# du rows in PSUM, the whole C product and the softplus product on GpSimd, the third convolution block on TensorE

## The chip, the cores and the metric

One core of a Trainium2 chip runs the whole program. The metric is the device time of one execution in microseconds. PE is TensorE, DVE is VectorE, ACT is ScalarE, POOL is GpSimd, SP is SyncE, whose queue issues most DMAs.

## What is computed

Images are cut into patches, projected and normalised (64 tokens for each of 16 images), joined by 77 text tokens each, and given a layer normalisation. Two Mamba blocks (forward and backward along the 141 tokens) then read that input, and their outputs are added. At last eight experts with two chosen for each token are applied. The kernel's middle, and all that the change touches, is the Mamba block:

```python
u, z = jnp.split(jnp.einsum('bld,ed->ble', x, in_w), 2, axis=-1)
u = silu(causal_depthwise_conv4(u) + conv_b)          # 384 channels
dt, Bm, Cm = jnp.split(jnp.einsum('bld,ed->ble', u, xproj_w), [12, 28], axis=-1)
delta = softplus(jnp.einsum('blr,dr->bld', dt, dt_w) + dt_b)
dA = exp(delta * A)                                   # 16 states
dBu = delta * Bm * u
h = dA_t * h + dBu_t                                  # scan over the tokens
y = einsum('bdn,bn->bd', h, C_t) + u * Dskip
y = (y * silu(z)) @ out_w.T
```

## The kernel before

The 16 images are worked on in four groups of four (GB), each in two directions: eight iterations `it`. An iteration has twelve steps k: four images times three blocks (MD) of 128 channels. In a step a tile of 128 channels x 16 states x 141 tokens (2256 columns) is made. Each engine has its own queue of instructions in the order of the code, and semaphores couple them.

**DVE** (`group`, line 1145) runs in step k: `scan` (line 1093; decay times state plus drive, along the tokens), `finish` (line 1123; the finished y of an image times silu(z)) after scans 1, 4, 7 and 10, `softplus_add` (line 1112) and `mult_b` (line 1082, the B product of step k + 1: a du row, repeated for 16 states, times B, written to the PSUM tile `inc`), then `add_out` (line 1131, the output projection is added to h) in steps 3 and 5, the three taps of the third convolution block (`conv`, line 1062) in step 2, `softplus_mult` (line 1117) in step 9, and `mult_c` (line 1105) for the last 2 of 16 states.

**POOL** (`mult_c`, line 1410) multiplies the scanned states 0 to 13 (1974 columns) by C, after DVE's share. **PE** adds the 16 states up with the identity, with D times u in front (`sum_states`, line 750); in step k it does the sum for state k - 2. Around these sums stand the inputs of the next iteration (`early_inputs`, line 807, `late_inputs`, line 824): projections of u (`proj_u`, line 682), convolution blocks 0 and 1 as products with diagonal matrices (line 698), `xproj`, `dt_proj`, projections of z, and for the previous iteration the output projection in two parts (`out_proj`, line 738). All of these write the same PSUM tile `pg`, so each waits until its forerunner has been read.

**ACT** makes the decays (`decay`, line 493, 16 exponentials a step; decay k waits for scan k - 2), and after decay k the copies out of `pg` (`early_steps`, line 506, `late_steps`, line 520), among them `conv_taps` (line 434, the diagonal matrices). SiLU, Exp and Ln each need another table loaded.

The scan of step k waits for decay k, for its B product and for the sum of step k - 3, whose buffer X it reuses. The finish product of image b waits for the sums of its three steps, and the next image's sums wait for it, since both use the PSUM tile `py`. SP loads B and C rows for an image, spread over all partitions, in two buffers (`load_chunk`, line 310).

## Time and profile before

| | us |
|---|---|
| median of 3 runs | 1229.4 (1225.34 to 1230.72) |
| the profiled execution | 1224.97 |
| its span | 1222.9 |
| busy: DVE | 1021.6 (84%) |
| busy: PE | 1014.3 (83%) |
| busy: ACT | 779.6 (64%) |
| busy: POOL | 565.0 (46%) |
| scans, first start to last start | 91.0 to 926.5 |

All times of a timeline are counted from the start of the span. The shares are means over unlike stages: the embedding and the layer normalisation up to 91 us, the eight iterations up to some 931 us, and the router and the experts behind them. An iteration is read from the start of one scan of step 0 to the next.

### The profile page before, as it was taken

What the parts mean: (1) busy time and instruction counts of PE and PEld (TensorE: products, weight loads), DVE (VectorE), ACT (ScalarE), POOL (GpSimd) and SP (SyncE); (2) the same over time, 40 slices, a digit from 0 to 9 for tenths busy, and PEclk for the clock granted to TensorE, in tenths of its full rate; (3) what the DMA queues carried; (4) which work ended last, traced back from release to release, by engine and by line L of the source; (5) the groups of instructions that cost most, each with busy time, mean ns of one, the idle gap of its engine ahead of it and who ended that gap; (6) DMA issues with size and microseconds to landing.
All of it is one profiled execution on the core that took longest, in us unless ns stands there. A gap on an engine that the chain in (4) does not pass through costs nothing. (4 is left out here: it accounts for less than half of the span.)

```text
span 1222.9 us, 18513 instructions
## 1 busy us (share of the span) xinstructions
PE 1014.3 (83%) x6422; PEld 915.5 (75%) x6422; DVE 1021.6 (84%) x1024; ACT 779.6 (64%) x2092; POOL 565.0 (46%) x192
## 2 busy tenths in 40 slices
PE   3978779898897979788897798965899449999997
PEld 2856668777776867787786787855788339999996
DVE  2668999999999999999999999899975665665563
ACT  0377998798869869787977986875461103333332
POOL 1003555455445454545545545444542056666664
PEclk8967899999988999999899899887888659999999
DMA  8240332223322223222233222330341912223232
GB/s 196 62 158 1 108 123 77 76 83 108 116 79 76 77 84 137 88 76 79 77 99 131 76 77 76 104 117 31 128 127 31 290 36 41 40 39 42 43 40 26
DMA packets 40454, 106.21 MB, mean 87 GB/s; under 512 B 10413, under 2 KB 27583, under 8 KB 32190
## 3 DMA queue, kind: packets, MB, share of 16 engines
q1 hardware_dynamic: 30718, 95.60, 24.3%
q0 software_dynamic: 9520, 9.61, 5.5%
q8 instruction: 42, 0.69, 0.2%
q14 instruction: 30, 0.25, 0.1%
q10 hardware_dynamic: 144, 0.07, 0.0%
HBM read 96.01 MB, written 8.44 MB: 85 GB/s over the span
## 5 line engine op out<-in xcount | busy, mean ns | idle before, releaser
L1417 POOL TENSOR_TENSOR work<-work 128x1974 f32<-128x1974 f32 x96 | 417.6, 4351 | 511.4 <-DVE work L1110 511.4
L502 ACT ACTIVATE work<-acts,negA 128x140 f32<-128x140 f32 x1536 | 474.0, 399 | 31.9 <-DVE work L1103 31.7
L1103 DVE TENSOR_TENSOR_SCAN work<-work,px 128x2256 f32<-128x2256 f32 x96 | 465.2, 4846 | 13.9 <-ACT work L502 11.7
L764 PE MATMUL px<-work,ident 128*128 128x141 f32 x2672 | 372.2, 300 | 6.1 <-POOL work L1417 6.0
L764 PEld LDWEIGHTS px<-work,ident 128*128 128x128 f32 x2672 | 364.2, 206 | 8.5 <-POOL work L1417 8.0
L1090 DVE TENSOR_TENSOR px<-acts,work 128x2256 f32<-128x2256 f32 x96 | 241.0, 2511 | 2.9
L677 PE MATMUL pg<-xT,work 96*128 (+1 forms) x360 | 105.8, 441 | 25.8 <-ACT acts L459 14.7
L1401 POOL DMA_INDIRECT out<-acts,xp_w x43 | 88.5, 2058 | 75.4 <-DMA out<-acts,xp_w 65.1
L677 PEld LDWEIGHTS pg<-xT,work 96*128 96x128 f32 x360 | 70.7, 206 | 46.9 <-issue 30.8
L757 PE MATMUL px<-acts,diagD 128*128 128x141 f32 x192 | 49.0, 341 | 68.0 <-DVE acts L1128 68.0
L631 ACT ACTIVATE acts<-pg,acts 128x128 f32<-128x128 f32 x132 | 38.9, 365 | 103.1 <-PE pg L954 103.1
L757 PEld LDWEIGHTS px<-acts,diagD 128*128 128x128 f32 x192 | 36.8, 215 | 87.2 <-DVE acts L1128 76.1
L945 PE MATMUL px<-acts 128*128 128x192 f32 x516 | 93.0, 330 | 0.0
L945 PEld LDWEIGHTS px<-acts 128*128 128x128 f32 x516 | 81.7, 190 | 3.2 <-ACT acts L631 0.3
L631 ACT ACTIVATE acts<-px,acts 128x128 f32<-128x128 f32 x126 | 37.1, 365 | 65.8 <-PE px L954 65.8
L761 PE MATMUL px<-work,ident 128*128 128x141 f32 x400 | 76.0, 321 | 0.0
L1321 DVE COPY acts<-work 96x1536 f32 x43 | 41.1, 956 | 39.8 <-DVE acts L1346 38.5
L710 PE MATMUL pg<-upad,diag_conv 128*128 128x282 f32 x240 | 62.2, 412 | 5.4 <-ACT upad L422 5.4
L761 PEld LDWEIGHTS px<-work,ident 128*128 128x128 f32 x400 | 66.2, 224 | 0.0
L954 PE MATMUL pg<-acts 96*128 96x128 f32 x528 | 65.2, 282 | 0.5 <-DVE acts L1337 0.5
L954 PEld LDWEIGHTS pg<-acts 96*128 96x128 f32 x528 | 64.2, 198 | 0.9 <-DVE acts L1337 0.9
L710 PEld LDWEIGHTS pg<-upad,diag_conv 128*128 128x128 f32 x240 | 45.6, 194 | 20.0 <-ACT upad L422 4.7
(165 smaller groups left out, 1097.0 us busy)
## 6 DMA issues: line engine op xcount, KB each, us to landing
work<-bc_rows SPq DMA_DIRECT2D x64, 1128.0 KB, 8.4
work<-in_W2b SPq DMA_DIRECT2D x8, 579.0 KB, 10.3
work<-in_W1T SPq DMA_DIRECT2D x8, 576.0 KB, 9.7
work<-in_patches SPq DMA_DIRECT2D x1, 2304.0 KB, 23.2
out<-h SPq DMA_DIRECT2D x1, 1440.0 KB
normalised<-acts SPq DMA_DIRECT2D x2, 480.0 KB
work<-in_patches SPq DMA_DIRECT2D x1, 768.0 KB, 8.0
work<-in_b SPq DMA_DIRECT2D x8, 96.0 KB, 11.0
```

The source lines that it names most:

```text
L502: last = nc.scalar.activation(rows[:, n, t0:t1], delta[:, s, m, b * L + t0:b * L + t1], ACT.Exp, scale=negA[:, d, m, n:n + 1])
L677: last = nc.tensor.matmul(dst[:, half, 0:HG], in_w[0:KD, d, c, 128 * m:128 * (m + 1)], xT[0:KD, c, bass.ds(g * GT + half * HG, HG)], start ...
L710: last = nc.tensor.matmul(dst[:, half, 0:HG], diag_conv[:, m, k, :], upad[:, m, 2 * half:2 * half + 2, o:o + L], start=(k == 0), stop=(k = ...
L757: nc.tensor.matmul(dst, diagD[:, d, m, :], us[:, d, m, b * L:(b + 1) * L], start=(m == 0), stop=False, skip_group_check=True)
L761: nc.tensor.matmul(dst, ident[:, :], X[:, k % 3, n * L:(n + 1) * L], start=False, stop=False, skip_group_check=True)
L764: end = nc.tensor.matmul(dst, ident[:, :], X[:, k % 3, n * L:(n + 1) * L], start=False, stop=(n == cm - 1), skip_group_check=True)
L945: last = nc.tensor.matmul(px[:, 2 + s % 2, 0:D], mid[:, s % 2, f, :], w2[s % 2][:, D * f:D * (f + 1)], start=(f == 0), stop=(f == FM - 1))
L954: last = nc.tensor.matmul(pair[s % 2][:, 2 * f // FM, ST * (f % (FM // 2)):ST * (f % (FM // 2) + 1)], w1[s % 2][0:KD, c, 128 * f:128 * (f ...
L1090: nc.vector.tensor_tensor(by_state(inc), du[:, s, m, b * L:(b + 1) * L].unsqueeze(1).to_broadcast([128, NS, L]), by_state(bc[:, b % 2, 0, ...
L1103: nc.vector.tensor_tensor_scan(x, dec, add, 0.0, ALU.mult, ALU.add).then_inc(scan_d, 1)
L1401: pool.indirect_dma_start(out, bass.IndirectOffsetOnAxis(to_now[:, s:s + 1], 0), ye[:, s], None, compute_op=ALU.add).then_inc(ye_st[s], 16)
L1417: nc.gpsimd.tensor_tensor(x, x, bc[:, b % 2, 1, 0:o], ALU.mult).then_inc(hc_pool, 1)
```

## The change

The B product reads its du row from PSUM. `copy_drive` copies the rows of two steps at a time (282 columns) behind the columns of `inc` in bank 4, in every odd step and ahead of step 0 of the next iteration. POOL multiplies all 16 states by C, right after the scan, except in the very last step, and it takes the softplus product ahead of its C product of step 9; in the last iteration it waits in step 2 for a normalisation on DVE. The third convolution block goes from DVE (and its first tap from ACT) to PE, with two sets of diagonal matrices used in turn. The order of the inputs changes on PE and on ACT: inputs "ahead" stand before the sum of a step, those "behind" after it. The first part of the output projection moves to step 0, its addition to h directly behind scan 0, and the first projection of u waits for that addition; the second part moves to step 2. The softplus sum moves from step 9 to step 8.

```diff
-CM = 14
+CM = NS
...
-CP = 2
+CP = MD
...
+        drive = px[:, 4, CW - 4 * 512:CW - 4 * 512 + 2 * L].rearrange("p (s t) -> p s t", s=2)
...
+        def place(k):
+
+            return k % 2 if k // 2 % 3 != 1 else 1 - k % 2
+
...
             def copy_u(it, m, src=pg):
 
                 act.wait_ge(u_mm, MD * it + m + 1)
-                if m < CP:
-                    need(act, conv_mm, CP * (it - 1) + m + 1)
-                else:
-                    need(act, conv_d, it)
+                need(act, conv_mm, CP * (it - 1) + m + 1)
                 nc.scalar.activation(upad[:, m, :, 3:3 + L].rearrange("p (a b) t -> p a b t", a=2),
                                      src[:, :, 0:HG].rearrange("p a (b t) -> p a b t", b=2), ACT.Copy).then_inc(u_cp, 1)
 
-            def first_tap(it, s, d):
-
-                m, o = CP, 0 if d == 0 else 6
+            def conv_taps(it, d, m):
+
+                need(act, conv_mm, CP * (it - 1) + m + 1 if m < 2 else CP * it + m - 1)
+                if CP > 2 and m == 0:
+                    need(act, conv_mm, CP * it)
+                for k in range(4):
+                    last = nc.scalar.activation(diag_conv[:, m % 2, k, :], ident[:, :], ACT.Copy, scale=conv_w[:, d, m, k:k + 1])
+                last.then_inc(taps_rdy, 1)
+
+            def copy_conv(it, s, d, m, src=pg):
+
+                act.wait_ge(conv_mm, CP * it + m + 1)
                 need(act, du_d, it - 1)
-                need(act, dA_rdy, KI * (it - 1))
-                act.wait_ge(u_cp, MD * (it + 1))
-                nc.scalar.activation(delta[:, s, m, :].rearrange("p (b t) -> p b t", b=GB), upad[:, m, :, o:o + L], ACT.Identity,
-                                     bias=chan[:, d, 0, m:m + 1], scale=conv_w[:, d, m, 0:1]).then_inc(tap_act, 1)
-
-            def conv_taps(it, d):
-
-                need(act, conv_mm, CP * it)
-                for m in range(CP):
-                    for k in range(4):
-                        last = nc.scalar.activation(diag_conv[:, m, k, :], ident[:, :], ACT.Copy, scale=conv_w[:, d, m, k:k + 1])
-                last.then_inc(taps_rdy, 1)
-
-            def copy_conv(it, s, d, m, src=pg):
-
-                act.wait_ge(conv_mm, CP * it + m + 1)
                 nc.scalar.activation(halves(delta[:, s, m, :]), src[:, :, 0:HG], ACT.Identity, bias=chan[:, d, 0, m:m + 1]).then_inc(c_cp, 1)
 
...
-            def early_steps(it, k, e):
-
-                if k == 0:
+            def copies_behind(it, k, e):
+
+                if k == 1:
                     copy_u(it + 1, 0)
-                    conv_taps(it + 1, e)
-                if k == 1:
-                    copy_u(it + 1, 1)
+                if k == 2:
                     copy_u(it + 1, 2)
-                    first_tap(it + 1, e, e)
+                if k == 4:
+                    copy_conv(it + 1, e, e, 2)
+                if k == 6:
+                    copy_dt(it + 1, e, e, 0)
+                if k == 7:
+                    copy_dt(it + 1, e, e, 2)
+                if k == 8:
+                    copy_z(it + 1, e, 0)
+                if k == 9:
+                    copy_z(it + 1, e, 1)
+
+            def copies_ahead(it, k, e):
+
+                if k < 2:
+                    if k == 1:
+                        copy_u(it + 1, 1)
+                    conv_taps(it + 1, e, k)
                 if k == 2:
                     copy_conv(it + 1, e, e, 0)
+                    conv_taps(it + 1, e, 2)
                 if k == 3:
                     copy_conv(it + 1, e, e, 1)
-
-            def late_steps(it, k, e):
-
+                if k == 4:
+                    silu_u(it + 1, e)
                 if k == 5:
-                    silu_u(it + 1, e)
+                    copy_dbl(it + 1)
                 if k == 6:
-                    copy_dbl(it + 1)
+                    copy_dt(it + 1, e, e, 1)
                 if k == 7:
-                    copy_dt(it + 1, e, e, 0)
-                    copy_dt(it + 1, e, e, 1)
+                    softplus_exp(it + 1, e)
                 if k == 8:
-                    copy_dt(it + 1, e, e, 2)
-                    softplus_exp(it + 1, e)
+                    softplus_ln(it + 1, e)
                 if k == 9:
-                    softplus_ln(it + 1, e)
-                    copy_z(it + 1, e, 0)
-                if k == 10:
-                    copy_z(it + 1, e, 1)
+                    copy_z(it + 1, e, 2)
                 if k == 11:
-                    copy_z(it + 1, e, 2)
                     silu_z(it + 1, e)
 
...
-            def proj_u(g, d, m):
+            def proj_u(g, d, m, prev):
                 it = 2 * g + d
-                if m == 0:
+                if m > 0:
+                    pe.wait_ge(u_cp, MD * it + m)
+                elif prev:
+                    pe.wait_ge(h_add, 2 * it - 3)
+                else:
                     pe.wait_ge(z_cp, MD * it)
-                else:
-                    pe.wait_ge(u_cp, MD * it + m)
                 in_proj(g, d, m, pg).then_inc(u_mm, 1)
...
-            def conv(it, d, m, dst=pg):
-
+            def conv(it, d, m, dst=pg, prev=False):
+
+                pe.wait_ge(taps_rdy, CP * it + m + 1)
                 if m == 0:
-                    pe.wait_ge(taps_rdy, it + 1)
                     pe.wait_ge(u_cp, MD * it + (2 if begins(it) else 3))
-                elif begins(it):
+                elif m == 1 and begins(it):
                     pe.wait_ge(u_cp, 3)
+                elif m == 1 and prev:
+                    pe.wait_ge(h_add, 2 * (it - 1))
                 else:
-                    pe.wait_ge(c_cp, CP * it + m)
+                    pe.wait_ge(c_cp, CP * it + (m - 1 if begins(it) else m))
                 for half in range(2):
                     for k in range(4):
                         o = k if d == 0 else 6 - k
-                        last = nc.tensor.matmul(dst[:, half, 0:HG], diag_conv[:, m, k, :],
+                        last = nc.tensor.matmul(dst[:, half, 0:HG], diag_conv[:, m % 2, k, :],
                                                 upad[:, m, 2 * half:2 * half + 2, o:o + L], start=(k == 0), stop=(k == 3))
                 last.then_inc(conv_mm, 1)
...
-                pe.wait_ge(hc_vec, KI * it + k + 1)
+                if cm < NS:
+                    pe.wait_ge(hc_vec, 1)
...
-            def early_inputs(it, n, e, k, late, prev):
-
-                if k == 0 and not late:
-                    proj_u(*n, 0)
-                if k == 0 and late:
-                    proj_u(*n, 1)
-                if k == 1 and late:
-                    proj_u(*n, 2)
-                if k in (1, 2) and late:
-                    conv(it + 1, e, k - 1)
-                if prev and k == 3 and late:
-                    pe.wait_ge(c_cp, CP * (it + 2))
+            def inputs_ahead(it, n, e, k, prev):
+
+                if prev and k == 0:
+                    pe.wait_ge(z_cp, MD * (it + 1))
                     out_proj(it - 1, e, 0)
-                if prev and k == 4 and late:
-                    pe.wait_ge(h_add, 2 * it - 1)
+                if k == 1:
+                    proj_u(*n, 1, prev)
+                if k in (2, 3):
+                    conv(it + 1, e, k - 2, prev=prev)
+                if k == 5:
+                    xproj(*n)
+                if k == 6:
+                    dt_proj(*n, 1)
+                if k == 9:
+                    proj_z(*n, 2)
+
+            def inputs_behind(it, n, e, k, prev):
+
+                if k in (0, 1):
+                    proj_u(*n, 2 * k, prev)
+                if prev and k == 2:
+                    pe.wait_ge(c_cp, CP * (it + 1) + 1)
                     out_proj(it - 1, e, 1)
-
-            def late_inputs(n, k, late):
-
-                if k == 5 and late:
-                    xproj(*n)
-                if k == 6 and late:
-                    dt_proj(*n, 0)
-                if k == 7 and not late:
-                    dt_proj(*n, 1)
-                if k == 7 and late:
-                    dt_proj(*n, 2)
-                if k >= 8 and k < 11 and late:
-                    proj_z(*n, k - 8)
+                if k == 3:
+                    conv(it + 1, e, 2)
+                if k in (5, 6):
+                    dt_proj(*n, 2 * (k - 5))
+                if k in (7, 8):
+                    proj_z(*n, k - 7)
 
...
-            def conv(it, s, d):
-
-                m = CP
-                dve.wait_ge(tap_act, it + 1)
-                dst = delta[:, s, m, :].rearrange("p (b t) -> p b t", b=GB)
-                for k in range(1, 4):
-                    o = k if d == 0 else 6 - k
-                    if k > 1:
-                        dve.wait_ge(tap_d, 2 * it + k - 1)
-                    nc.vector.scalar_tensor_tensor(dst, upad[:, m, :, o:o + L], conv_w[:, d, m, k:k + 1], dst, ALU.mult, ALU.add)\
-                        .then_inc(conv_d if k == 3 else tap_d, 1)
-
             by_state = lambda x: x.rearrange("p (n t) -> p n t", n=NS)
 
             def zero_column(it, d, k):
@@ -1079,15 +1075,22 @@
                 need(dve, scan_d, KI * it + k - 1)
                 nc.vector.memset(by_state(dA[:, k, :])[:, :, t0:t0 + 1], 0.0).then_inc(zero_col, 1)
 
-            def mult_b(it, s, k):
-
-                b, m = k // MD, k % MD
+            def copy_drive(it, s, k):
+
                 if k == 0:
                     dve.wait_ge(du_d, it + 1)
+                need(dve, dbu_d, KI * it + k)
+                x0, x1 = sorted(GB * (i % MD) + i // MD for i in (k, k + 1))
+                nc.vector.tensor_copy(drive, du[:, s].rearrange("p m (b t) -> p (m b) t", b=GB)[:, x0:x1 + 1:x1 - x0, :]).then_inc(drive_cp, 1)
+
+            def mult_b(it, s, k):
+
+                b, m = k // MD, k % MD
+                dve.wait_ge(drive_cp, KI // 2 * it + k // 2 + 1)
                 if m == 0:
                     dve.wait_ge(bc_ld[b % 2], 64 * it + 32 * (b // 2) + 32)
                 need(dve, scan_d, KI * it + k)
-                nc.vector.tensor_tensor(by_state(inc), du[:, s, m, b * L:(b + 1) * L].unsqueeze(1).to_broadcast([128, NS, L]),
+                nc.vector.tensor_tensor(by_state(inc), drive[:, place(k), :].unsqueeze(1).to_broadcast([128, NS, L]),
                                         by_state(bc[:, b % 2, 0, :]), ALU.mult).then_inc(dbu_d, 1)
 
...
-            def softplus_mult(it, s):
-
-                dve.wait_ge(delta_d, it + 1)
-                dve.wait_ge(us_rdy, it + 1)
-                nc.vector.tensor_tensor(du[:, s], delta[:, s], us[:, s], ALU.mult).then_inc(du_d, 1)
...
-                        if prev and more and k == 5:
-                            add_out(g - 1 if d == 0 else g, it - 1, 1)
+                        if prev and more and k == 0:
+                            add_out(g - 1 if d == 0 else g, it - 1, 0)
                         if not more and k in (3, 4):
                             add_out(g, it - 1, k - 3)
                         if not more and k == 0:
@@ -1165,22 +1162,20 @@
                             reciprocal_root(5, TP, 0, 3 * GTILES)
                             dve.wait_ge(dA_rdy, KI * it)
                             normalise_xa(0, 3 * GTILES)
-                        if more and k == 9:
+                        if more and k == 8:
                             softplus_add(it + 1, e)
                         if more and k == KI - 1:
                             zero_column(it + 1, e, 0)
+                            copy_drive(it + 1, e, 0)
                             mult_b(it + 1, e, 0)
                         elif k + 1 < KI:
+                            if k % 2 == 1:
+                                copy_drive(it, d, k + 1)
                             mult_b(it, d, k + 1)
-                        if more and k == 2:
-                            conv(it + 1, e, e)
-                        if prev and more and k == 3:
-                            add_out(g - 1 if d == 0 else g, it - 1, 0)
-                        if more and k == 9:
-                            softplus_mult(it + 1, e)
-                        mult_c(it, k, not more)
-
-            conv(0, 0, 0)
...
                 b, o = k // MD, by_pool(it, k, last) * L
                 if k % MD == 0:
                     pool.wait_ge(bc_ld[b % 2], 64 * it + 32 * (b // 2) + 32)
-                pool.wait_ge(hc_vec, KI * it + k + 1)
+                if last and k == KI - 1:
+                    pool.wait_ge(hc_vec, 1)
+                pool.wait_ge(scan_d, KI * it + k + 1)
                 x = X[:, k % 3, 0:o]
                 nc.gpsimd.tensor_tensor(x, x, bc[:, b % 2, 1, 0:o], ALU.mult).then_inc(hc_pool, 1)
 
+            def softplus_mult(it, s):
+
+                pool.wait_ge(us_rdy, it + 1)
+                pool.wait_ge(delta_d, it + 1)
+                nc.gpsimd.tensor_tensor(du[:, s], delta[:, s], us[:, s], ALU.mult).then_inc(du_d, 1)
+
             def group(g, last):
                 for d in range(2):
+                    it, more = 2 * g + d, d == 0 or not last
                     for k in range(KI):
+                        if more and k == 9:
+                            softplus_mult(it + 1, 1 - d)
+                        if not more and k == 2:
+                            pool.wait_ge(xa_rdy, 3 * GTILES)
                         mult_c(2 * g + d, k, last and d == 1)
```

## Rows read from the trace of the kernel before

**Rows 1.** Stretch: its us; busy PE, PEld, DVE, ACT, POOL; clock, DMA, GB/s.

```profile
193.80:297.00 103.20, 89.51 (x562) 79.76 (x561) 101.82 (x51) 86.16 (x229) 53.79 (x13) 0.95 0.28 91
```

**Rows 2.** Who waited for whom on DVE, 85 to 935 us: total, times, longest.

```profile
DVE acts L1128 <- PE px L764: 19.4, 6, 5.5
DVE work L1103 <- ACT work L502: 11.7, 8, 3.4
```

**Rows 3.** Groups by line: out<-in, count, busy us, mean ns, idle before and releaser.

```profile
L1103 DVE TENSOR_TENSOR_SCAN work<-work,px 128x2256 f32<-128x2256 f32 x96 | 465.2, 4846 | 13.9 <-ACT work L502 11.7 <-PE px L764 2.2
L1417 POOL TENSOR_TENSOR work<-work 128x1974 f32<-128x1974 f32 x96 | 417.6, 4351 | 511.4 <-DVE work L1110 511.4
...
L1090 DVE TENSOR_TENSOR px<-acts,work 128x2256 f32<-128x2256 f32 x96 | 241.0, 2511 | 2.9
...
L1110 DVE TENSOR_TENSOR work<-work 128x282 f32<-128x282 f32 x96 | 43.8, 456 | 0.0
L1321 DVE COPY acts<-work 96x1536 f32 x43 | 41.1, 956 | 39.8 <-DVE acts L1346 38.5 <-issue 1.3
...
L1071 DVE SCALAR_TENSOR_TENSOR acts<-upad,conv_w,acts 128x564 f32<-128x564 f32 x24 | 19.3, 804 | 0.6
...
L1121 DVE TENSOR_TENSOR acts<-acts 128x1692 f32<-128x1692 f32 x8 | 15.3, 1915 | 0.0
L1115 DVE SCALAR_TENSOR_TENSOR acts<-acts 128x1692 f32<-128x1692 f32 x8 | 15.2, 1897 | 0.0
```

**Rows 4.** DVE's timeline, 400 to 462 us: start, us, line, operation.

```profile
400.42 4.85 DVE L1103 TENSOR_TENSOR_SCAN work<-work,px 128x2256 f32<-128x2256 f32 x1
...
434.66 0.94 DVE L1137 TENSOR_TENSOR h<-h,pg 94x768 f32 x1
...
440.65 0.57 DVE L1128 TENSOR_TENSOR acts<-px,acts 128x423 f32<-128x423 f32 x1
441.14 2.50 DVE L1090 TENSOR_TENSOR px<-acts,work 128x2256 f32<-128x2256 f32 x1
...
451.90 4.85 DVE L1103 TENSOR_TENSOR_SCAN work<-work,px 128x2256 f32<-128x2256 f32 x1
456.78 2.52 DVE L1090 TENSOR_TENSOR px<-acts,work 128x2256 f32<-128x2256 f32 x1
459.21 0.45 DVE L1110 TENSOR_TENSOR work<-work 128x282 f32<-128x282 f32 x1
```

**Rows 5.** PE's timeline, 402 to 483 us (two records are one matmul).

```profile
402.69 2.06 PE L677 MATMUL pg<-xT,work 96*128 x8
...
419.51 3.97 PE L710 MATMUL pg<-upad,diag_conv 128*128 128x282 f32 x16
...
431.32 0.40 PE L757 MATMUL px<-acts,diagD 128*128 128x141 f32 x2
...
435.65 2.19 PE L745 MATMUL pg<-out_w,acts 128*94 128x192 f32 x12
...
479.50 3.21 PE L677 MATMUL pg<-xT,work 96*128 x8 [2.06 <-ACT acts L459]
```

**Rows 6.** ACT's timeline, 406 to 507 us.

```profile
406.49 0.62 ACT L422 ACTIVATE upad<-pg 128x564 f32<-128x564 f32 x1
...
412.24 4.93 ACT L502 ACTIVATE work<-acts,negA 128x140 f32<-128x140 f32 x16
...
423.51 0.73 ACT L445 ACTIVATE acts<-pg,chan 128x564 f32<-128x564 f32 x1 [0.89 <-PE pg L710]
...
437.95 1.28 ACT L452 ACT_TABLE_LOAD   x1 [0.77 <-PE pg L745]
439.24 1.61 ACT L452 ACTIVATE acts<-acts 128x1692 f32<-128x1692 f32 x1
...
503.76 2.44 ACT L439 ACTIVATE diag_conv<-ident,conv_w 128x128 f32<-128x128 f32 x8
```

More of the change, by code:

```diff
@@ L562, in group @@
                             continue
-                        early_steps(it, k, e)
-                        if begins(it) and k == 4:
+                        copies_behind(it, k, e)
+                        copies_ahead(it, k, e)
+                        if begins(it) and k == 3:
                             silu_z(0, 0)
-                        late_steps(it, k, e)
             def copy_xa(n):
@@ L589, in _ @@
             act.wait_ge(ld_w[0], 16 * 7)
-            conv_taps(0, 0)
+            conv_taps(0, 0, 0)
+            conv_taps(0, 0, 1)
             root(3, 128, NT - ET + 2, ET - 2)
@@ L866, in inputs @@
                             return
-                        early_inputs(it, n, e, k, late, prev)
-                        late_inputs(n, k, late)
+                        if late:
+                            inputs_behind(it, n, e, k, prev)
+                        else:
+                            inputs_ahead(it, n, e, k, prev)
                     for k in range(KI):
@@ L1171, in group @@
                             zero_column(it + 1, e, 0)
+                            copy_drive(it + 1, e, 0)
                             mult_b(it + 1, e, 0)
                         elif k + 1 < KI:
+                            if k % 2 == 1:
+                                copy_drive(it, d, k + 1)
                             mult_b(it, d, k + 1)
-                        if more and k == 2:
-                            conv(it + 1, e, e)
-                        if prev and more and k == 3:
-                            add_out(g - 1 if d == 0 else g, it - 1, 0)
-                        if more and k == 9:
-                            softplus_mult(it + 1, e)
-                        mult_c(it, k, not more)
-            conv(0, 0, 0)
+                        if prev and more and k == 2:
+                            add_out(g - 1 if d == 0 else g, it - 1, 1)
+                        if not more and k == KI - 1:
+                            mult_c(it, k, True)
             dve.wait_ge(emb_h[1], 16 * 5)
@@ L1194, in _ @@
             softplus_add(0, 0)
+            dve.wait_ge(delta_d, 1)
+            dve.wait_ge(us_rdy, 1)
             zero_column(0, 0, 0)
-            softplus_mult(0, 0)
+            nc.vector.tensor_tensor(du[:, 0], delta[:, 0], us[:, 0], ALU.mult).then_inc(du_d, 1)
+            copy_drive(0, 0, 0)
             mult_b(0, 0, 0)
```

17 lines of the change are left out of this document (7 added, 10 removed).

## Prediction

> **What bounds the kernel now.** I read the granted clock and the shares of the page first, then busy time by stretch, then who waited for whom on DVE, then the groups of instructions, then the timelines of single engines over one iteration. The kernel's middle is eight iterations (four groups of four images, two directions), each of twelve steps k. In the six regular ones, which run from the scan at 193.8 us to that at 813.3 us, an iteration takes 103.2 us. In the first of them DVE is busy for 102 us, PE for 90, ACT for 86 and POOL for 54 [rows 1]; the others differ by 3 us at most. In the loop DVE waits 31 us for PE ahead of finish products and for ACT's decays ahead of scans, up to 5.5 at once [rows 2]; over a third of it lies in the last iteration, and a regular one waits some 1 to 4 us. So DVE sets the end, but PE has only 13 us of room, and its work lies unevenly: that decides this case.
>
> **DVE, part by part.** Durations are from [rows 3] and the distances between starts from [rows 4]. A plain step is a scan (4.88 us to the start of the B product), the B product (2.43 to the next start) and DVE's share of the C product (0.45, of which some 0.4 counts): 7.78 from the scan at 451.90 to the next.
> - The C product leaves DVE: minus 0.4 in each of 12 steps. But the scan then stands right behind the B product that it needs, without 0.1 us of overlap: a step is 4.88 + 2.52 + 0.05 = 7.45. This is 3.6 per iteration.
> - The three taps of the third convolution block: minus 3 x 0.8 = 2.4. The softplus product: minus 1.85.
> - New are six copies of two du rows (282 columns) into PSUM. No row has such a copy. The nearest rows are DVE's 282-column product, 0.46, and the 1536-column copy, 0.96, which is 0.62 ns a column and would give 0.2 to 0.3. I take 0.45, less 0.1 of overlap: 2.1 per iteration, and keep 0.25 as the lower end.
> - The B product with du from PSUM: no row has both an input and the output in PSUM. The finish product reads PSUM (423 columns, 0.57) and costs 1.36 ns a column with its fixed part; the 282-column product from SBUF costs 1.6. I take no change, with 0.3 us on either side.
>
> An unhindered iteration of the new DVE is 12 x 7.45 + 2.1 + four finish products (4 x 0.38) + two additions to h (0.87 + 0.44) + the softplus sum (1.7) + memsets (0.2) = 96.2 us, 7.0 less than now.
>
> Of the copy rows show only what is above. The Trainium skill (VectorE: DVE Perf Modes, "Why PSUM operands drop a tier") says that an fp32 operation with a PSUM operand runs one element a cycle; the 0.62 ns of the copy inside SBUF would then not carry over. That would uphold 0.45; otherwise an iteration would be about 1 us shorter.
>
> **POOL.** It multiplies 16 states, not 14: 4.35 x 2256 / 1974 = 4.98 us [rows 3], and starts at the end of the scan, not 2.9 us later. It gets the softplus product (1692 columns, 3.73 by the same scale). 12 x 4.98 + 3.7 = 63.5 of at least 96: hidden. What queues behind the softplus product is the C product of state 9; it ends some 15.7 us after scan 8, before the sum that needs it, since that waits for the finish product after scan 10. SP's queue loses one wait and nothing is late there.
>
> **PE and ACT.** A sum over the states costs PE 4.3 us, a u or z projection 2.06, a convolution block 3.97, the second part of the output projection 2.19 [rows 5]. ACT: 0.65 for a copy of u, 0.73 for one of the convolution, 1.22 for the four taps of one block, 4.93 for a decay, 1.28 for a table load, 1.61 for a SiLU [rows 6]. The third block adds 4.0 to PE in each iteration, and it stands in front of the sum over state 2. More weighty is where the first projection goes. Now u0 is done long before scan 0 ends. After, u0 needs the first addition to h (they share pg), and that stands behind scan 0 on DVE. So from there PE has u0, u1, sum 11, u2, conv 0, sum 0, output part 1, conv 1, sum 1, conv 2 and sum 2 before DVE may do the finish product behind scan 4: 3 x 2.06 + 3 x 3.97 + 2.19 + 4 x 4.3 = 37.5 us. Now it is u1 to sum 2, from 402.7 to 435.65: 33 us, begun 2.6 us before scan 0 ends and done 30.4 after it [rows 4, 5]. Unhindered, the new DVE would want that finish product 32 us after scan 0 (four steps of 7.45, both additions, one finish product and one or two du copies). It can't have it before 1 + 37.5 = 38.5.
>
> **The walk.** Times from the end of scan 0, each the later of what it waits for. The first addition ends at 0.95. u0 runs 1.0 to 4.2: PE has idled over 3 us, and after 2.06 us idle the same projection took 3.21 instead of 2.06 [rows 5]. ACT copies it to 4.9; u1 5.0 to 7.1; sum 11 to 11.4. DVE had wanted the finish product at 8.3 and gets it at 11.5: 3.2 lost, with two du copies, the B product and scan 2 queued behind. Scan 2 starts at 15.0. ACT meanwhile: copy, taps, decay 2 to 14.0, copy of u2 to 14.6. conv 0 14.7 to 18.7, copy 19.4, taps 20.6, decay 3 to 25.5. PE: sum 0 to 23.0, output part 1 to 25.2; DVE's second addition waits for it, and scan 3 starts at 25.8 and not at 22.9: 2.9 lost. conv 1 (its pg comes free with that addition) to 29.8, copy 30.5, decay 4 to 35.5: scan 4 starts at 35.5, 2.0 late. sum 1 to 34.1, conv 2 to 38.1, sum 2 to 42.4: the finish product at 42.5, 2.1 late. ACT: copy of conv 2 to 38.9, table, SiLU, table, decay 5 to 48.0: scan 5 at 48.0, 2.6 late. Together 12.8 us. From scan 5 on I find no wait on DVE over 1 us: seven steps of 7.45, a scan, four du copies, two finish products, the softplus sum and a memset give 61.0. The iteration is 48.0 + 61.0 = 109.0, against 103.2: 5.8 longer.
>
> **Ends of the kernel.** Ahead of the loop the third convolution block comes between conv 1 and the projections on PE: 3.9 us, in place of DVE work that hid behind a wait. The first iteration has no addition to h, so u0 is not held, but conv 2 and ACT's taps delay steps 3 to 5: by the same walk plus 2, between minus 6 and plus 5. The last iteration gains some 2 us in its first steps; after them PE and ACT alternate in the router and set the pace, as now (the long waits of 5.5 in [rows 2]).
>
> **Sum.** 6 x 5.8 + 3.9 + 2 - 2 = 38.7. The profiled execution took 1224.97, 4.4 below the median 1229.4; the same step from the median gives 1268.
>
> **Rivals.**
> 1. DVE stays the bound (not slower). If the waits of the walk don't come, because ACT's decays and PE's sums run far enough ahead, an iteration is 96.2: 6 x -7.0, -6 for the first, +3.9 and -2 make -46: 1183. It decides in favour of this if PE has its eleven pieces of work done by 32 us after scan 0. For it: DVE is the busiest engine today. Against it: 37.5 us of PE work don't fit in there. Chance 0.13.
> 2. Only PE's own work counts, and the handing back and forth through pg is hidden: finish product at 38.5, scan 5 at 44.2 by ACT's chain, an iteration of 105.2: 6 x 2.0 + 3.9 = 16: 1245. Chance 0.12.
> 3. The clock falls in PE's new idle time. The projection of [rows 5] lost 1.15 after one idle of 2 us; if two or three such places lie on the walk, an iteration is some 3 us longer still: 1286. The granted clock is 0.95 of full now in such a stretch [rows 1], and at 479.50 the projection ran at something near the lower of its two levels, 1.2 GHz against 2.4. Chance 0.12.
> 4. DVE and POOL hold each other up. The rows show POOL's C product only beside a scan, which reads one operand from SBUF and one from PSUM; both keep their time within 1%. The new softplus sum, with two operands in SBUF, falls beside the C product of state 8. It waits for nothing and starts 0.1 us before the scan ends, so POOL would be the one to wait, 1.8 us, and that is hidden. The other way round DVE waits 5 us in seven iterations: 35 more, 1303. Chance 0.03. The Trainium skill (SBUF — State Buffer, "Who interferes with whom") says that a DVE instruction with two SBUF inputs contends with a GpSimd one that reads SBUF, and one with a single SBUF input does not; by it the B product from PSUM may lie beside POOL, and the softplus sum may not.
>
> **Numbers.** The forecast, 1268, has 0.60 (1250 to 1280). The range 1226 to 1292 takes in rivals 2 and 3 and leaves out 1 and 4 and the tails. A measurement tells about 0.5% from no change. Faster by more 0.13 (rival 1), within it 0.04 (the lower tail of rival 2), slower 0.83.
>
> **What would show it.** In a regular iteration after: DVE waits of 2 to 3 us for PE ahead of the finish product behind scan 1 and behind scan 4 and ahead of the second addition, and for ACT's decay ahead of scans 4 and 5; PE idle about 3 us ahead of u0; plain steps of 7.45 from scan 6 on; POOL's product at 4.98 and DVE's B product still at 2.5; an iteration of 109. Wrong would be the forecast if u0 starts before scan 0 ends, if the B product changes its time by over 0.3 us (some 3 us per iteration), or if the waits fall mostly on scans 6 to 11, where I see none.

## The result, and the profile after

The changed kernel takes 1302.8 us (median of 4 runs, 1300.8 to 1303.9) against 1227.4 for the kernel before in the same comparison: ratio 1.0614, with an interval of 1.0575 to 1.0653. Slower was forecast, at 1268; the time lies above the range, which ended at 1292.

The six regular iterations hold most of it. From the start of one scan of step 0 to the next:

| | before | after | forecast |
|---|---|---|---|
| start of the first scan, us | 91.0 | 90.1 | +3.9 |
| first iteration | 102.8 | 113.0 | +2 |
| regular iteration, mean of six | 103.2 | 115.0 | 109.0 |
| from the last iteration's first scan to the end of the span | 409.6 | 406.9 | -2 |
| span | 1222.9 | 1299.8 | |

Busy time in the first regular iteration after, with the columns of [rows 1]:

```profile
203.10:318.90 115.80, 98.18 (x565) 85.64 (x565) 95.64 (x39) 85.97 (x229) 64.97 (x14) 0.87 0.23 81
```

DVE is busy for 96 us of 116, against 102 of 103: it has less to do and waits more. The granted clock of PE has fallen from 0.95 to 0.87 and its busy time has grown by 9 us, of which the third convolution block explains 4. Who waited for whom on DVE, in the six regular iterations after (columns of [rows 2]):

```profile
DVE work L1106 <- ACT work L493: 53.8, 32, 2.9
DVE acts L1125 <- PE px L770: 42.1, 13, 6.8
DVE h L1134 <- PE pg L750: 11.8, 6, 2.4
```

These are 107.7 us, 18.0 an iteration; in the same six iterations before they were 13.7, or 2.3. The waits are what the change costs: without them an iteration would be 97.0 us now and 100.9 before. The groups of instructions after that answer to [rows 3]:

```profile
L1417 POOL TENSOR_TENSOR work<-work 128x2256 f32<-128x2256 f32 x96 | 485.6, 5059 | 494.6 <-DVE work L1106 475.9 <-DVE work L1113 9.7 <-DVE acts L1139 8.9
...
L1106 DVE TENSOR_TENSOR_SCAN work<-work,px 128x2256 f32<-128x2256 f32 x96 | 466.0, 4854 | 81.3 <-ACT work L493 73.5 <-PE px L770 1.7
...
L1093 DVE TENSOR_TENSOR px<-px,work 128x2256 f32<-128x2256 f32 x96 | 241.3, 2513 | 4.8 <-DVE px L1084 1.6
...
L1423 POOL TENSOR_TENSOR acts<-acts 128x1692 f32<-128x1692 f32 x7 | 26.4, 3768 | 0.0
...
L1084 DVE COPY px<-acts 128x282 f32<-128x282 f32 x48 | 21.1, 439 | 0.0
```

The C product of 16 states on POOL takes 5.06 in the mean (4.94 to 5.00 where nothing disturbs it), its softplus product 3.8. The B product takes 2.51 with its du row in PSUM, as it did from SBUF, and a copy of two du rows 0.44. The timeline of DVE in the first regular iteration after, behind scan 0, which ends at 207.96 (it answers to [rows 4]):

```profile
207.90 0.93 DVE L1134 TENSOR_TENSOR h<-h,pg 94x768 f32<-94x768 f32 x1
...
211.39 4.85 DVE L1106 TENSOR_TENSOR_SCAN work<-work,px 128x2256 f32<-128x2256 f32 x1
222.79 0.60 DVE L1125 TENSOR_TENSOR acts<-px,acts 128x423 f32<-128x423 f32 x1 [6.55 <-PE px L770]
...
226.43 4.85 DVE L1106 TENSOR_TENSOR_SCAN work<-work,px 128x2256 f32<-128x2256 f32 x1
...
235.61 0.55 DVE L1134 TENSOR_TENSOR h<-h,pg 94x384 f32<-94x384 f32 x1 [1.68 <-PE pg L750]
...
246.04 4.85 DVE L1106 TENSOR_TENSOR_SCAN work<-work,px 128x2256 f32<-128x2256 f32 x1 [1.91 <-ACT work L493]
...
258.31 4.85 DVE L1106 TENSOR_TENSOR_SCAN work<-work,px 128x2256 f32<-128x2256 f32 x1 [2.88 <-ACT work L493]
...
266.19 4.85 DVE L1106 TENSOR_TENSOR_SCAN work<-work,px 128x2256 f32<-128x2256 f32 x1
271.15 2.52 DVE L1093 TENSOR_TENSOR px<-px,work 128x2256 f32<-128x2256 f32 x1
273.80 4.85 DVE L1106 TENSOR_TENSOR_SCAN work<-work,px 128x2256 f32<-128x2256 f32 x1
...
303.11 4.85 DVE L1106 TENSOR_TENSOR_SCAN work<-work,px 128x2256 f32<-128x2256 f32 x1 [2.52 <-ACT work L493]
```

The waits of the forecast's walk are all there: 6.55 us ahead of the finish product behind scan 1, 1.68 ahead of the second addition, then decays ahead of scans 4 and 5. There are also waits that the walk did not have; the longest is 2.52 us, ahead of scan 10. PE in the same iteration (it answers to [rows 5]):

```profile
208.98 3.55 PE L678 MATMUL pg<-xT,work 96*128 96x282 f32 x8 [2.38 <-DVE h L1134]
213.35 4.10 PE L678 MATMUL pg<-xT,work 96*128 96x282 f32 x8 [0.82 <-ACT upad L421]
217.25 0.68 PE L762 MATMUL px<-acts,diagD 128*128 128x141 f32 x2
217.72 5.04 PE L770 MATMUL px<-work,ident 128*128 128x141 f32 x32
222.59 2.06 PE L678 MATMUL pg<-xT,work 96*128 96x282 f32 x8
...
293.41 4.10 PE L678 MATMUL pg<-xT,work 96*128 96x282 f32 x8 [7.07 <-ACT acts L450]
```

Here most of u0, all of u1 and the first part of the sum over state 11 run at the lower level of the clock: the mean granted clock is 0.58 of full over u0, 0.50 over u1 and up to 219.0 us, 0.74 from there to 220.5, and 1.00 after that. u0 starts 2.4 us after PE's last work and takes 3.55 us instead of 2.06, u1 4.10, the sum 5.5 instead of 4.3. The last row is the third projection of z: 7.07 us idle, then 4.10.

### The profile page after: what moved, and what is told of

It reads as the page before. It is cut to its first block and busy times, and to the rows that moved or that the text cites. A ratio compares the mean times of both kernels' runs of the same rounds, so it can differ in the third digit from the quotient of the medians.

```text
span 1299.8 us, 18804 instructions
## 1 busy us (share of the span) xinstructions
PE 1064.7 (82%) x6550; PEld 951.3 (73%) x6550; DVE 984.1 (76%) x946; ACT 788.1 (61%) x2124; POOL 657.1 (51%) x199
## 5 line engine op out<-in xcount | busy, mean ns | idle before, releaser
L1417 POOL TENSOR_TENSOR work<-work 128x2256 f32<-128x2256 f32 x96 | 485.6, 5059 | 494.6 <-DVE work L1106 475.9
L770 PE MATMUL px<-work,ident 128*128 128x141 f32 x3052 | 425.5, 301 | 2.3 <-POOL work L1417 2.3
L770 PEld LDWEIGHTS px<-work,ident 128*128 128x128 f32 x3052 | 419.4, 208 | 2.6 <-POOL work L1417 2.6
L1093 DVE TENSOR_TENSOR px<-px,work 128x2256 f32<-128x2256 f32 x96 | 241.3, 2513 | 4.8 <-DVE px L1084 1.6
L678 PE MATMUL pg<-xT,work 96*128 (+1 forms) x360 | 128.8, 515 | 79.8 <-ACT acts L450 49.5
L678 PEld LDWEIGHTS pg<-xT,work 96*128 96x128 f32 x360 | 83.2, 242 | 112.4 <-issue 90.5
L715 PE MATMUL pg<-upad,diag_conv 128*128 128x282 f32 x352 | 91.5, 413 | 15.0 <-ACT upad L421 10.3
L715 PEld LDWEIGHTS pg<-upad,diag_conv 128*128 128x128 f32 x352 | 66.7, 194 | 36.3 <-issue 11.8
L632 ACT ACTIVATE acts<-px,acts 128x128 f32<-128x128 f32 x126 | 37.2, 365 | 66.3 <-PE px L962 66.3
L1319 DVE COPY acts<-work 96x1536 f32 x43 | 41.1, 956 | 39.8 <-DVE acts L1344 38.5
L437 ACT ACTIVATE acts<-pg,chan 128x564 f32<-128x564 f32 x22 | 16.1, 730 | 74.5 <-PE pg L715 74.5
L962 PE MATMUL px<-acts 96*128 96x128 f32 x504 | 59.7, 275 | 0.0
## 6 DMA issues: line engine op xcount, KB each, us to landing
work<-in_W2b SPq DMA_DIRECT2D x8, 579.0 KB, 11.4
```

What stands on the lines that cost most here:

```text
L632: last = nc.scalar.activation(mid[:, s % 2, f, :], pair[s % 2][:, bank, ST * (f - fs[0]):ST * (f - fs[0] + 1)], ACT.Relu, bias=w2[s % 2][: ...
L678: last = nc.tensor.matmul(dst[:, half, 0:HG], in_w[0:KD, d, c, 128 * m:128 * (m + 1)], xT[0:KD, c, bass.ds(g * GT + half * HG, HG)], start ...
L715: last = nc.tensor.matmul(dst[:, half, 0:HG], diag_conv[:, m % 2, k, :], upad[:, m, 2 * half:2 * half + 2, o:o + L], start=(k == 0), stop= ...
L770: end = nc.tensor.matmul(dst, ident[:, :], X[:, k % 3, n * L:(n + 1) * L], start=False, stop=(n == cm - 1), skip_group_check=True)
L962: last = nc.tensor.matmul(pair[s % 2][:, 2 * f // FM, ST * (f % (FM // 2)):ST * (f % (FM // 2) + 1)], w1[s % 2][0:KD, c, 128 * f:128 * (f ...
L1093: nc.vector.tensor_tensor(by_state(inc), drive[:, place(k), :].unsqueeze(1).to_broadcast([128, NS, L]), by_state(bc[:, b % 2, 0, :]), ALU. ...
```

## The experiments

All times are medians beside runs of the kernel before on the same chip. "Iteration" is the mean of the six regular ones in the profiled execution.

**1. The first addition ahead of scan 0.** One statement moved on DVE:

```diff
                     for k in range(KI):
+                        if prev and more and k == 0:
+                            add_out(g - 1 if d == 0 else g, it - 1, 0)
                         scan(it, d, k)
...
-                        if prev and more and k == 0:
-                            add_out(g - 1 if d == 0 else g, it - 1, 0)
```

> The changed kernel with one line moved: the first addition to h stands ahead of scan 0 on DVE, not behind it. Theory (u0 is held by scan 0, and eleven pieces of PE work are held behind it): u0 starts some 4 us earlier, PE does not idle before it and its clock stays, the 15.2 us from scan 1 to scan 2 fall to 9 or 10, and the iteration from 115 to 107 to 110: 1262 to 1280. Rival (it is the third convolution block on PE, 4 us more work there, that sets the pace): u0 moves, but scans 3 to 5 come as late as now, iteration 113 or more, 1290 or more.

Measured: 1274.3, ratio 1.0389 (1.0352 to 1.0425), iteration 109.6. DVE and then PE in its second regular iteration:

```profile
314.23 0.94 DVE L1134 TENSOR_TENSOR h<-h,pg 94x768 f32 x1
315.09 4.84 DVE L1106 TENSOR_TENSOR_SCAN work<-work,px 128x2256 f32<-128x2256 f32 x1
...
322.66 4.85 DVE L1106 TENSOR_TENSOR_SCAN work<-work,px 128x2256 f32<-128x2256 f32 x1
```

```profile
317.82 2.06 PE L678 MATMUL pg<-xT,work 96*128 x8
320.71 2.14 PE L678 MATMUL pg<-xT,work 96*128 x8 [0.82 <-ACT upad L421]
```

u0 stands directly behind the sum over state 10, PE doesn't idle, and both projections run at the upper level. The step from scan 1 to scan 2 falls from 15.2 to 8.4 us in this iteration, and from 13.8 to 8.4 in the mean of the six. So holding u0 behind scan 0, with the clock that it costs, is worth 5.4 us in each iteration, and the whole kernel is 28 us shorter. The iteration came out inside the expected 107 to 110; the load theory alone is ruled out.

**2. The clock alone.** The changed kernel, with idle matmuls in PE's waits:

```diff
+            def keep_busy(n):
+                for _ in range(n):
+                    nc.tensor.matmul(px[:, 5, MD * L:512], ident[:, :], ident[:, 0:512 - MD * L], start=False, stop=False, skip_group_check=True)
...
             def proj_u(g, d, m, prev):
                 it = 2 * g + d
+                if prev and m < 2:
+                    keep_busy((14, 4)[m])
```

(likewise 20 ahead of the second `dt_proj` and 40 ahead of the third `proj_z`)

> The changed kernel with idle matmuls on PE (89 columns each, into unused columns of py's bank, nothing reads them) ahead of four waits: 14 ahead of u0, 4 ahead of u1, 20 ahead of dt1, 40 ahead of z2. Order and dependencies stay. Theory (the idle time ahead of these lowers the granted clock, and that is what I under-priced): u0 and u1 take 2.1 us each and not 3.6 and 4.1, sum 11 takes 4.3, z2 2.1; the finish product behind scan 1 comes 3 to 4.6 us earlier and scan 10 some 2 us; 6 x 5 to 6 us off, 1267 to 1275. Rival (order and waits alone set the pace, the clock follows from them and costs nothing): within 5 us of the changed kernel, 1298 to 1308.

Measured: 1288.9, ratio 1.0505 (1.0476 to 1.0534), iteration 112.2. PE from the idle matmuls ahead of u0 to sum 11:

```profile
320.99 3.25 PE L686 MATMUL px<-ident 128*128 128x89 f32 x28
324.08 2.10 PE L678 MATMUL pg<-xT,work 96*128 x8
326.01 1.02 PE L686 MATMUL px<-ident 128*128 128x89 f32 x8
327.00 2.14 PE L678 MATMUL pg<-xT,work 96*128 x8
328.98 0.41 PE L773 MATMUL px<-acts,diagD 128*128 128x141 f32 x2
329.22 4.03 PE L781 MATMUL px<-work,ident 128*128 128x141 f32 x32
```

u1 takes 2.14 and the sum 4.3. The wait of the finish product is 2.6 us shorter where it was longest (12.4 instead of 15.0 from scan 1 to scan 2), but the step from scan 2 to scan 3 gives back 0.5 and that from scan 9 to scan 10 another 0.2. The kernel gains 2.8 us an iteration and 14 in all: half of what I expected, and neither theory's number.

That is less than the clock costs, since the idle matmuls held up the work that they were to help. The addition that releases u0 ended at 321.88 here:

```profile
320.95 0.93 DVE L1145 TENSOR_TENSOR h<-h,pg 94x768 f32 x1
```

u0 starts 2.2 us later, directly behind the fourteen; in the first four regular iterations it is 2.0 to 2.5 us late in this way. In the last two it is only 0.3 and 0.7 us late. There the steps from scan 1 to scan 2 take 10.65 and 10.96 us and the iterations 111.0 and 111.1. The forty ahead of the third projection of z start it 3.1 us after the copy that it waits for, against 0.14 in the changed kernel, so this run tells nothing of the clock at that place. The changed kernel holds the same experiment by itself: in its fifth iteration PE idles only 0.35 us ahead of u0, and then

```profile
557.21 2.16 PE L678 MATMUL pg<-xT,work 96*128 x8 [0.35 <-DVE h L1134]
560.19 2.14 PE L678 MATMUL pg<-xT,work 96*128 x8 [0.82 <-ACT upad L421]
562.17 0.41 PE L762 MATMUL px<-acts,diagD 128*128 128x141 f32 x2
562.41 4.03 PE L770 MATMUL px<-work,ident 128*128 128x141 f32 x32
```

and the step from scan 1 to scan 2 takes 10.65 us there, not 15. That iteration takes 112.2 us, where the three before it take 116.0 in the mean. So where nothing else is held up, the clock costs about 4 to 5 us an iteration (112.2 and 111.0 against 116.0; an estimate, from three iterations in two executions). Experiment 1 has both, the clock and the hold, at 109.6; what it gains beyond that 112.2, some 2.7 us, is what the hold costs without the clock.

**3. The third projection of z behind the sum.** Experiment 1, and:

```diff
             def inputs_ahead(it, n, e, k, prev):
-                if k == 9:
-                    proj_z(*n, 2)
...
             def inputs_behind(it, n, e, k, prev):
-                if k in (7, 8):
+                if k in (7, 8, 9):
                     proj_z(*n, k - 7)
...
-                if k == 9:
+                if k == 10:
                     copy_z(it + 1, e, 2)
```

> add_first with one more move: the third projection of z stands behind the sum of step 9 on PE, not ahead of it, and its copy on ACT after decay 10, not after decay 9. Theory: in add_first ACT waits 4.3 us for z2 between decay 9 and decay 10, and the step from scan 9 to scan 10 takes 10.28 instead of 7.9; PE idles 7 us before z2 and runs it at the lower clock. With the move that step takes 7.9 to 8.3 and the iteration goes from 109.6 to 107: 1257 (1252 to 1264). Rival (decay 10 is then late for SiLU of z or the wait moves to scan 0 of the next iteration): 1270 or more.

Measured: 1260.2, ratio 1.0284 (1.0254 to 1.0314), iteration 107.2. The step from scan 9 to scan 10 went from 10.28 to 7.9 us, as expected. DVE's waits in its six regular iterations:

```profile
DVE work L1104 <- ACT work L493: 37.2, 24, 2.9
DVE h L1132 <- PE pg L750: 14.8, 10, 2.1
DVE acts L1123 <- PE px L770: 9.7, 7, 1.7
```

ACT's decays fell from 54.1 to 37.2. What is left, 10.3 us an iteration, lies on scans 3 to 5, on scans 8 and 9 and at the turn to the next iteration.

**4. PE's load with the third block.** Experiment 1, with one tap of that block instead of four:

```diff
+                taps = range(4) if m < 2 else range(1)
                 for half in range(2):
-                    for k in range(4):
+                    for k in taps:
```

> add_first with three of the four taps of the third convolution block left out on PE (1.0 us of PE instead of 4.0; the output is no longer the reference's). It shows what PE's load with that block is worth in the changed order. Theory (this load is the second cause: sum 2, the SiLU and decay 5 come late by it): the steps from scan 3 to scan 5, 9.7 and 12.3 in add_first, lose 3 us together, iteration 106.5, about 1256. Rival (only order and ACT's copies between decays count): less than 1 us an iteration, 1267 or more.

Measured: 1251.6 (one run), iteration 106.9. The step from scan 4 to scan 5 goes from 12.34 to 9.88; that from scan 3 to scan 4 stays at 9.7. The chain through conv 2, SiLU and decay 5 is real and worth 2.7 us an iteration for 3 us of PE. The wait ahead of scan 4 doesn't depend on this load; that it hangs on conv 1 and its copy alone is read from the order of the code and not tested.

**5. The move to POOL without the new order.** The kernel before with `copy_drive`, the C product of all states and the softplus product on POOL; order and convolution untouched:

```diff
-CM = 14
+CM = NS
...
+                            if k % 2 == 1:
+                                copy_drive(it, d, k + 1)
                             mult_b(it, d, k + 1)
...
-                        if more and k == 9:
-                            softplus_mult(it + 1, e)
-                        mult_c(it, k, not more)
...
                     for k in range(KI):
+                        if more and k == 10:
+                            softplus_mult(it + 1, 1 - d)
                         mult_c(2 * g + d, k, last and d == 1)
```

> The kernel before with two parts of the change alone: du rows in PSUM with the whole C product on POOL, and the softplus product on POOL (ahead of its C product of step 10). The convolution stays on DVE, the order of inputs and additions stays. Theory (the harm is all in the order and in PE's load, the move off DVE is a small gain): a plain step goes from 7.73 to 7.60, twelve of them gain 1.6 us and the six copies cost 1.7, so these cancel; the softplus product gives 1.8 in seven iterations: 1214 (1208 to 1221). Rival (POOL with 16 states and the softplus product, or the B product from PSUM, holds something up): 1227 or more.

Measured: 1224.3, ratio 0.999 (0.997 to 1.0009), iteration 103.1. No gain, and above the expected 1208 to 1221, though under the rival's 1227. The step from scan 2 to scan 3 takes 12.1 us instead of 10.15, by DVE's convolution taps (three instructions, 2.48 before):

```profile
213.78 2.52 DVE L1099 TENSOR_TENSOR px<-px,work 128x2256 f32<-128x2256 f32 x1
216.20 4.80 DVE L1073 SCALAR_TENSOR_TENSOR acts<-upad,conv_w,acts 128x564 f32<-128x564 f32 x3
220.92 4.85 DVE L1112 TENSOR_TENSOR_SCAN work<-work,px 128x2256 f32<-128x2256 f32 x1
```

**6. The taps ahead of POOL's product.** Experiment 5, and:

```diff
                         scan(it, d, k)
+                        if more and k == 2:
+                            conv(it + 1, e, e)
...
-                        if more and k == 2:
-                            conv(it + 1, e, e)
...
                     for k in range(KI):
+                        if more and k == 2:
+                            pool.wait_ge(conv_d, it + 2)
```

> The kernel before with du rows in PSUM, the whole C product and the softplus product on POOL (as in old_order_pool), and the three convolution taps on DVE moved from behind the B product of step 2 to right behind scan 2; POOL waits for them before its C product of step 2. In old_order_pool they took 4.80 us beside POOL's C product instead of 2.48, and the step from scan 2 to scan 3 went from 10.15 to 12.12. Theory (two SBUF operands on DVE wait for POOL): the taps take 2.4 again, that step falls to 10.0 and the six iterations to 101.1: 1212 (1207 to 1217). Rival (the taps are slowed by something else, or POOL's later start holds up the sums): 1221 or more.

Measured: 1218.2, ratio 0.9949 (0.9925 to 0.9973), iteration 102.0. A little over the expected range (1207 to 1217), and the only version that beats the kernel before, by 6 us. DVE:

```profile
310.10 4.85 DVE L1112 TENSOR_TENSOR_SCAN work<-work,px 128x2256 f32<-128x2256 f32 x1
314.87 2.46 DVE L1073 SCALAR_TENSOR_TENSOR acts<-upad,conv_w,acts 128x564 f32<-128x564 f32 x3
317.25 2.51 DVE L1099 TENSOR_TENSOR px<-px,work 128x2256 f32<-128x2256 f32 x1
```

The taps take 2.46 us again and the step 9.8. The iteration would be shorter still (99.7 in two of six), but in two the finish product behind scan 7 waits over 4 us for PE, whose sum over state 5 took 6.9 us instead of 4.3, much of it at the lower clock. Filling PE's idle time in this version, and in the kernel before, was not tried on the chip.

**7. Only the C product on POOL.** Experiment 5 with the softplus product left on DVE.

```diff
                     for k in range(KI):
-                        if more and k == 10:
-                            softplus_mult(it + 1, 1 - d)
                         mult_c(2 * g + d, k, last and d == 1)
```

> The kernel before with du rows in PSUM and the whole C product on POOL alone; the softplus product and the convolution stay on DVE. Theory (port): the softplus product on DVE, two SBUF operands, comes 4.3 us after scan 9's end, beside POOL's C product of state 9, which itself starts 1.8 late; it waits 1 to 3 us. Against old_order_pool the seven iterations get 1.8 + 1 to 3 us longer: 1244 to 1258. Rival (no contention, only the moved work counts): 1224 + 7 x 1.85 = 1237.

Measured: 1250.3, ratio 1.0192 (1.016 to 1.0225), iteration 107.2. DVE's softplus product takes 3.81 us instead of 1.9, and its start lies within POOL's product of state 9: it ends 1.8 us after that product. That one, too, is long; the softplus sum began on DVE 0.16 us ahead of it. DVE, then POOL:

```profile
389.56 3.81 DVE L1130 TENSOR_TENSOR acts<-acts 128x1692 f32<-128x1692 f32 x1
```

```profile
385.00 6.58 POOL L1433 TENSOR_TENSOR work<-work 128x2256 f32<-128x2256 f32 x1 [2.62 <-DVE work L1112]
```

**8. The B product from SBUF.** The changed kernel without `copy_drive`:

```diff
-                            if k % 2 == 1:
-                                copy_drive(it, d, k + 1)
...
-                nc.vector.tensor_tensor(by_state(inc), drive[:, place(k), :].unsqueeze(1).to_broadcast([128, NS, L]),
+                nc.vector.tensor_tensor(by_state(inc), du[:, s, m, b * L:(b + 1) * L].unsqueeze(1).to_broadcast([128, NS, L]),
```

> The changed kernel with the B product reading its du row from SBUF again and without the six copies per iteration. Theory (port: two SBUF operands on DVE beside a GpSimd operation): B product and C product start together at the end of a scan and one of them waits for the other; POOL's product goes from 4.98 to about 7.4 if DVE comes first, DVE's from 2.51 to about 7.5 if POOL does, which would be some 5 us in each step and up to 1700 in all. Rival (no contention, the copies are for nothing): 2.51 and 4.98 stay and the kernel is 8 to 12 us shorter than the changed one, about 1292.

Measured: 1466.4 (one run), iteration 137.7. DVE's B products, then POOL's C products, in two steps:

```profile
403.29 2.52 DVE L1094 TENSOR_TENSOR px<-acts,work 128x2256 f32<-128x2256 f32 x1
...
425.59 7.29 DVE L1094 TENSOR_TENSOR px<-acts,work 128x2256 f32<-128x2256 f32 x1
```

```profile
403.34 7.29 POOL L1414 TENSOR_TENSOR work<-work 128x2256 f32<-128x2256 f32 x1 [7.68 <-DVE work L1107]
...
425.57 4.95 POOL L1414 TENSOR_TENSOR work<-work 128x2256 f32<-128x2256 f32 x1 [7.41 <-DVE work L1107]
```

At 403.3 DVE began 0.05 us sooner: it took its 2.52, and POOL's product 7.29. At 425.6 POOL began 0.02 us sooner: it took 4.95, and DVE's product 7.29. The times fit one waiting for nearly the whole of the other, and a plain step is mostly 12.4 us instead of 7.6.

## Why the prediction was right and wrong

**Right: what decides, and its place.** "Before 38.5" and the walk named u0 held behind scan 0, the eleven pieces of PE work behind it, and the places of the waits. All of them came: the finish product behind scan 4 starts 44.4 us after scan 0's end, for a walk that had 42.5 and a DVE that would have been ready at 32. Experiments 1 and 4 show two causes apart: 5.4 us an iteration by the hold with the clock that it costs, 2.7 by three quarters of the third block.

**Right: the prices of what moved.** POOL's C product (4.98 forecast and measured), its softplus product (3.73 against 3.8), the copy (0.45 against 0.44, cost per copy 0.28 against 0.35), the B product unchanged at 2.51. By the Trainium skill (VectorE: DVE Perf Modes, "Why PSUM operands drop a tier") the copy should run at one column a cycle. The trace agrees: 0.44 us for 282 columns is the time of the 282-column product, 0.46, which has two inputs, and not the 0.2 to 0.3 that 0.62 ns a column would give.

**Wrong: the clock ("u0 runs 1.0 to 4.2").** I gave u0 the lower clock and let u1 and sum 11 have the upper one. The trace has u1 and the first part of the sum at the lower too: u1 4.10 us for 2.1, the sum 5.5 for 4.3. Sum 11 ended 14.8 us behind scan 0 instead of 11.4. That is 3.4 us on the wait, and 2.4 still stood at scan 5, which came 50.35 behind scan 0 and not 48.0. Rival 3 was this, with a chance of 0.12; the waits were where it said, and 1286 was still too low.

**Wrong: "From scan 5 on I find no wait on DVE over 1 us".** From the start of scan 5 to the end of the next scan 0 the trace has 65.4 us for my 61.0: waits of 1.07, 0.61 and 2.52 ahead of scans 8, 9 and 10. The last comes from z2, which stands ahead of sum 7: PE idles 7 us, runs z2 at the lower clock, and ACT holds decay 10 for it. The prediction walked PE and ACT only up to scan 5, and took the rest as free of waits. Experiment 3 takes this one away.

**Wrong: "a step is 4.88 + 2.52 + 0.05 = 7.45".** It is 7.61 (from 266.19 to 273.80: 4.96, then 2.65). A scan behind its own B product starts 0.13 us after the product's end. Less its waits an iteration is 97.0 and not 96.2, still close; but the old one without its waits is 100.9, so the gain on DVE was never the 7.0 that I set against 103.2, and my own parts (3.6, 2.4 and 1.85, less 2.1) come to 5.75. DVE's share of the C product frees 0.15 us a step and not 0.33, 1.8 an iteration, and the six copies take back 1.7. Experiment 5 agrees: its gain is the step from scan 9 to scan 10, 9.7 us instead of 11.2, which the softplus product has left.

**Wrong: the first iteration ("by the same walk plus 2").** It is 10.2 us longer. The first convolution block took 7.02 us there and not 3.97, after 4.38 us idle:

```profile
107.93 7.02 PE L715 MATMUL pg<-upad,diag_conv 128*128 128x282 f32 x16 [4.38 <-ACT upad L421]
```

I had the lower clock in no step of that walk, though PE idles most there (26.6 us, against 17.6 in the first regular iteration). This block explains 3 of the 8.2 us that I missed; the rest was not taken apart.

**Wrong: the start ("3.9 us").** The first scan starts at 90.1 us, not later. The block does take 3.97 us of PE ahead of the projections, but the first scan of the versions with it on PE begins at 90.1 to 93.2 and of those without at 88.5 to 91.6; the difference of the means is about 2 us, of the size of the scatter.

On the spans the forecast was 38 us short: 6 x 6.0 in the regular iterations and 8.2 in the first, less 4.8 at the start and 0.7 at the end. So the two steps that decide it are the clock on the walk and the waits behind scan 5, 6.8 us together in the first regular iteration.

**Open: the reason for the old place of the convolution.** The forecast took the move of the taps as 2.4 us saved on DVE. Experiments 5 and 6 show a second use: beside POOL's earlier product the taps cost 4.8. But moved ahead of it they cost 2.46 again, so the change did not have to load PE. Whether the changed order, with all its waits tuned away, would beat experiment 6 stays open: experiments 3 and 4 were not combined, nor with the clock.

**The port.** Rival 4 stood for DVE and POOL holding each other up. Where I saw it, at the softplus sum, it came as the likelier half: DVE first (1.89 us from 287.90), POOL's product 6.55 us, hidden:

```profile
288.06 6.55 POOL L1417 TENSOR_TENSOR work<-work 128x2256 f32<-128x2256 f32 x1 [4.35 <-DVE work L1106]
```

That rival's 1303 is the measured time by chance: DVE did not wait there. The Trainium skill (SBUF — State Buffer, "Who interferes with whom") says that a DVE instruction with two SBUF inputs contends with a GpSimd instruction that reads SBUF, and that the one issued first keeps the pair; experiment 8 agrees in both orders, 7.29 us for whichever came second.

## What to carry to other kernels

Before an addition is moved on one engine, ask what another engine may not start until it has run: here 0.9 us of DVE work held 37.5 us of PE work. When PE idles a few microseconds in a walk, price what follows at the lower clock too and not the first instruction alone (here a whole projection and part of a sum), and carry the walk of every engine to the end of the iteration. An idle instruction put into a wait can outlast it: look when the work behind it was released, before its gain is taken for the price of the clock. An engine freed of a small instruction that stood between two dependent ones wins much less than its length.

## What was not expected of the hardware

- DVE and POOL took turns at full length even for a lead of 0.02 us, and a three-instruction tap chain on DVE (2.46 us alone) took 4.80 beside a C product.
- After 2.4 to 2.5 us idle PE ran most of u0, u1 and, in four of these five iterations, the first part of sum 11 at the lower clock, and scan 2 came 13.4 to 15.2 us after scan 1 in five of the six regular iterations; in the sixth, after 0.35 us idle, all of it ran at the upper one (10.65 us).
- 78 idle matmuls per iteration on PE, none of them read, made the changed kernel 14 us faster, though they held up u0 by 2 us and more in four of six iterations.
